# A fourth ring place for streamed weights, in exchange for one kept piece

**Trace summary.** How to read it: one execution, slowest core, us unless ns; L and a number is a source line. 1 busy time by engine, 2 the same in 40 slices (tenths; PEclk the granted TensorE clock), 3 DMA queues, 4 the chain that set the end, 5 groups by cost and what they waited for, 6 DMA issues and landing times. The chain is left out here.

```text
span 675.3 us, 12970 instructions
## 1 busy us (share of the span) xinstructions
PE 652.1 (97%) x5696; PEld 341.5 (51%) x5696; DVE 319.9 (47%) x666; ACT 96.6 (14%) x164; POOL 78.5 (12%) x93
## 2 busy tenths in 40 slices
PE   9999999999999999999998998999999999899996
PEld 4488888864545545555455433433433443244442
DVE  2796558742875587556756611020120102011897
ACT  2302011122310000000002120102011201110221
POOL 1020010000012331133213000000000000030222
PEclk9999999999999999999999999999999999999999
DMA  8960000044149231031229899969998997999943
GB/s 328 418 234 1 3 2 1 1 172 173 65 172 430 116 126 63 4 121 63 99 83 386 316 404 424 414 250 419 380 354 330 343 360 262 403 338 379 413 173 125
DMA packets 28424, 154.43 MB, mean 229 GB/s; under 512 B 3696, under 2 KB 4944, under 8 KB 15440
## 3 DMA queue, kind: packets, MB, share of 16 engines
q1 hardware_dynamic: 24192, 144.58, 55.3%
q10 hardware_dynamic: 4176, 9.01, 3.6%
HBM read 141.53 MB, written 12.06 MB: 227 GB/s over the span
## 5 line engine op out<-in xcount | busy, mean ns | idle before, releaser
L1716 PE MATMUL ps<-mem 128*32 128x512 f32 x1024 | 131.0, 593 | 1.7 <-ACT mem L599 1.7
L1602 PE MATMUL ps<-mem 128*128 128x512 f32 x256 | 113.5, 594 | 0.0
L1425 PE MATMUL ps<-mem 128*128 128x256 f32 x448 | 100.2, 382 | 0.0
L599 ACT ACTIVATE mem<-ps 128x512 f32<-128x512 f32 (+1 forms) x83 | 45.6, 560 | 365.1 <-PE ps L1383 227.1
L1425 PEld LDWEIGHTS ps<-mem 128*128 128x128 f32 x448 | 84.1, 190 | 12.4 <-issue 1.0
L1397 PE MATMUL ps<-mem 128*128 128x512 f32 x192 | 86.3, 597 | 0.0
L1262 DVE TENSOR_TENSOR mem<-ps,mem 128x512 f32<-128x512 f32 x16 | 11.1, 691 | 143.5 <-PE ps L1716 135.8
L1602 PEld LDWEIGHTS ps<-mem 128*128 128x128 f32 x256 | 47.1, 190 | 52.5 <-issue 52.1
L1838 PE MATMUL ps<-mem 128*32 128x256 f32 x1024 | 65.4, 380 | 3.7 <-DMA mem<-in_L_ffn_d_w_dram 3.6
L1826 PE MATMUL ps<-mem 128*32 128x512 f32 x512 | 64.0, 594 | 4.3 <-DMA mem<-in_L_ffn_d_w_dram 4.2
L520 POOL TENSOR_TENSOR mem<-mem 128x1 f32<-128x1 f32 (+3 forms) x26 | 18.9, 727 | 397.8 <-DVE mem L1235 195.5
(11 more groups left out here) (163 smaller groups left out, 519.3 us busy)
## 6 DMA issues: line engine op xcount, KB each, us to landing
mem<-in_L_ffn_d_w_dram SPq DMA_DIRECT2D x82, 1024.0 KB, 7.4
mem<-in_x_dram SPq DMA_DIRECT2D x2, 2048.0 KB, 19.4
mem<-in_xT_dram SPq DMA_DIRECT2D x2, 2048.0 KB, 25.5
mem<-in_WqT_dram SPq DMA_DIRECT2D x4, 1024.0 KB, 24.7
mem<-in_WoT_dram SPq DMA_DIRECT2D x1, 4096.0 KB, 12.5
mem<-in_x_dram SPq DMA_DIRECT2D x8, 512.0 KB, 3.5
mem<-in_L_ffn_agg_w_dram SPq DMA_DIRECT2D x4, 1024.0 KB, 6.6
mem<-in_L_ffn_gate_w_dram SPq DMA_DIRECT2D x1, 4096.0 KB, 16.9
```

The costliest lines, as they stand in the source:

```text
L599: return nc.scalar.activation(dst, src, ACT.Copy)
L1425: last = nc.tensor.matmul(to, w[:, k, :], xs[:, k, :], start=k == 0, stop=k == QUAD - 1)
L1602: last = nc.tensor.matmul(bank(2 + n), oT[:, g, k, :], woT[:, k, n * BANK:(n + 1) * BANK], start=(k == 0), stop=(k == KD - 1))
L1716: last = nc.tensor.matmul(bank(4 + n)[r, :], zT[:, k, r], gw[:, k, n * BANK:(n + 1) * BANK], start=(k == 0), stop=(k == KD - 1))
```

**Starting point.**

| what | value |
|---|---|
| time, median of 3 (lowest to highest) | 676.28 us (675.59 to 681.8) |
| profiled execution: time | 677.17 us |
| profiled execution: span | 675.3 us |
| TensorE (PE) busy | 652.1 us, 97% of the span |
| VectorE (DVE) busy | 319.9 us, 47% |
| ScalarE (ACT) busy | 96.6 us, 14% |
| GpSimd (POOL) busy | 78.5 us, 12% |
| HBM read / written | 141.53 MB / 12.06 MB |
| mean granted TensorE clock | 0.999 |

**Task.**

```python
x_norm = layer_norm(x, in_gamma, in_beta)
thought = x_norm[:, -1, :] @ agg_w + agg_b          # 32 rows, agg_w is 1024 x 1024
for _ in range(4):                                  # four refinement steps
    t = layer_norm(thought, pn_gamma, pn_beta)
    t = gelu(t @ d1_w + d1_b)                       # d1_w is 1024 x 4096
    thought = thought + (t @ d2_w + d2_b)           # d2_w is 4096 x 1024
broadcast = (thought @ bc_w + bc_b)[:, None, :]     # bc_w is 1024 x 1024
gate = sigmoid(x @ gate_w + gate_b)
out = layer_norm(x + gate * broadcast, out_gamma, out_beta)
```

**Modification.** The second place of the old key and value weights (R_WKV + SLOT), which held the kept piece q = 4, becomes the fourth place of the ring. The kept pieces become 14: q = 29 is streamed in every step, and the kept pieces from q = 4 to q = 27 move on to the place that the next kept piece had. All four pieces of agg go through the ring, so agg has no place of its own; that place, which was filled with q = 20 during step 0, is now filled with q = 18 ahead of it. The four pieces of bc are each asked for behind one streamed piece of the last step (q = 11, 21, 23, 26), where before one was asked for behind q = 10 and three behind the last streamed piece.

```diff
-        agg_last = shaped(take(SLOT, R_WO + 3 * SLOT), j=2, n=D)
...
-        ring = [take(SLOT, R_T + (1 + i) * SLOT) for i in range(3)]
-
-        resident = [take(SLOT, R_WKV + i * SLOT) for i in range(2)] + [take(SLOT, R_O + i * SLOT) for i in range(4)] \
+        ring = [take(SLOT, R_T + (1 + i) * SLOT) for i in range(3)] + [take(SLOT, R_WKV + SLOT)]
+
+        resident = [take(SLOT, R_WKV)] + [take(SLOT, R_O + i * SLOT) for i in range(4)] \
             + [take(SLOT, R_WO + i * SLOT) for i in range(4)] \
             + [take(SLOT, R_BC), take(SLOT, R_U + 6 * D), take(SLOT, R_BC + SLOT), take(SLOT, R_U + 2 * D)]
...
-        bc_slot = resident[0:2] + resident[6:8]
+        bc_slot = resident[0:1] + resident[5:8]
...
-        RESIDENT_Q = [2, 4, 5, 8, 9, 12, 14, 16, 18, 20, 22, 24, 27, 29, 30]
+        RESIDENT_Q = [2, 4, 5, 8, 9, 12, 14, 16, 18, 20, 22, 24, 27, 30]
+        BC_AT = [11, 21, 23, 26]
...
-            for m in (1, 2):
+            for m in range(1, AGG):
                 sp.dma_start(shaped(ring[m], j=2, n=D), agg_w[m]).then_inc(slot_in[m], 16)
             sp.dma_start(gw, gate_w).then_inc(gw_loaded, 16)
-            for r in range(2):
-                load_resident(r, res_wkv)
+            load_resident(0, res_wkv)
...
-            sp.dma_start(agg_last, agg_w[AGG - 1]).then_inc(agg_loaded, 16)
-            load_resident(5, res_o)
-            for r in (6, 7, 8):
+            load_resident(4, res_o)
+            for r in range(5, LATE):
                 load_resident(r, res_wo)
...
-            load_resident(10, res_one[10])
+            load_resident(9, res_one[9])
...
-            m = AGG - 1
+            m = AGG
             for step in range(STEPS):
                 for q in STREAMED_Q:
                     sp.wait_ge(slot_used, m - RING + 1)
...
                     if step == 0 and q == 7:
                         sp.wait_ge(c_full, 2 * G)
                         store_x2(G - 1)
-                        load_resident(9, res_one[9])
                     if step == 0 and q == 11:
                         sp.wait_ge(h_ready, G)
+                        load_resident(10, res_one[10])
+                    if step == 0 and q == 15:
                         load_resident(11, res_one[11])
-                    if step == 0 and q == 15:
-                        load_resident(12, res_one[12])
                     if step == 0 and q == 19:
                         sp.wait_ge(x2_stored, 16 * G)
                         sp.wait_ge(zv_ready, 2)
-                        load_resident(13, res_one[13])
+                        load_resident(12, res_one[12])
...
-                    if step == STEPS - 1 and q == 10:
-                        load_bc(0)
+                    if step == STEPS - 1 and q in BC_AT:
+                        load_bc(BC_AT.index(q))
...
-            for n in range(1, AGG):
-                load_bc(n)
...
-            for n in range(AGG - 1):
+            for n in range(AGG):
                 streamed(n)
                 used.one(rows_product(n, shaped(ring[n], j=2, n=D)))
-            pe.wait_ge(agg_loaded, 16)
-            rows_product(AGG - 1, agg_last).then_inc(agg_full, 1)
...
```

More of the change, by code:

```diff
@@ L189, in build @@
         parted_at = [0, D, D + BANK, D + BANK + W4, SLOT]
-        bc_slot = resident[0:2] + resident[6:8]
+        bc_slot = resident[0:1] + resident[5:8]
         RING, RES = len(ring), len(resident) + 1
         assert R_STATE + 2 * 2 * BT * 48 + 2 * P == R_U + 8 * D
+        LATE = 9
         D1P = 2 * KD
@@ L279, in build @@
         res_wkv, res_o, res_wo = sem("res_wkv"), sem("res_o"), sem("res_wo")
-        res_one = {r: sem(f"res_one{r}") for r in range(9, RES)}
+        res_one = {r: sem(f"res_one{r}") for r in range(LATE, RES)}
         zv_ready, zr_ready = sem("zv_ready"), sem("zr_ready")
@@ L288, in build @@
         x2_stored = sem("x2_stored")
-        agg_loaded, agg_full = sem("agg_loaded"), sem("agg_full")
         old_loaded, zx_loaded = sem("old_loaded"), sem("zx_loaded")
@@ L345, in used_to @@
             assert q in STREAMED_Q
-            return AGG - 1 + step * len(STREAMED_Q) + STREAMED_Q.index(q) + 1
+            return AGG + step * len(STREAMED_Q) + STREAMED_Q.index(q) + 1
         def piece_source(q):
@@ L413, in _ @@
                 sp.wait_ge(y_full, 4 * i)
-                load_resident(1 + i, res_o)
+                load_resident(i, res_o)
             sp.wait_ge(y_full, 2 * G)
-            sp.dma_start(agg_last, agg_w[AGG - 1]).then_inc(agg_loaded, 16)
-            load_resident(5, res_o)
-            for r in (6, 7, 8):
+            load_resident(4, res_o)
+            for r in range(5, LATE):
                 load_resident(r, res_wo)
@@ L1251, in _ @@
                 level(l)
-            dve.wait_ge(agg_full, 1)
+            dve.wait_ge(slot_used, AGG)
             then(tt(th, bank(6)[:, 0:W4], packed["agg_b"], ALU.add))
@@ L1777, in _ @@
             pe.wait_ge(a_free, turned_thought)
-            for n in range(AGG - 1):
+            for n in range(AGG):
                 streamed(n)
                 used.one(rows_product(n, shaped(ring[n], j=2, n=D)))
-            pe.wait_ge(agg_loaded, 16)
-            rows_product(AGG - 1, agg_last).then_inc(agg_full, 1)
-            arrival = {RESIDENT_Q[0]: (res_wkv, 32), RESIDENT_Q[2]: (res_o, 64), RESIDENT_Q[6]: (res_wo, 48)}
-            for r in range(9, RES):
+            arrival = {RESIDENT_Q[0]: (res_wkv, 16), RESIDENT_Q[1]: (res_o, 64), RESIDENT_Q[5]: (res_wo, 64)}
+            for r in range(LATE, RES):
                 arrival[RESIDENT_Q[r]] = (res_one[r], 16)
```

**Predicted.** TensorE was taken to set the pace in the four refinement steps, with the weight stream close behind. 676.3 - 5 (streamed-piece waits) - 1.2 (broadcast wait) + 1 (new waits) = 671 us, range 667 to 676 us.

**Outcome.** The edit hardly moved the run time (-0.42%).

| what | before | changed |
|---|---|---|
| median of 16 runs each (lowest to highest) | 678.5 us (675.59 to 681.8) | 675.5 us (673.21 to 677.92) |
| ratio to before, 95% interval | | 0.9958 (0.9942 to 0.9973) |
| profiled execution: time / span | 677.17 / 675.3 us | 674.09 / 672.3 us |
| TensorE (PE) busy | 652.1 us | 652.7 us |
| HBM read | 141.53 MB | 144.67 MB |

The change makes the kernel faster by 0.42%, 2.9 us. (The median of before is 678.5 us over all 16 runs; 676.28 us was that of the first three.) The 3.1 MB more that are read are four more streamed pieces of 1.05 MB, one in each step, less the one kept piece that was loaded once.

A forecast was written before the change was run, and what follows sets the result against it.

The forecast's parts named there:

- What bounds the stretch: Four refinement steps: TensorE sets the pace, the weight stream follows close behind; TensorE loses 9.0 us in all to transfers.
- Streamed pieces asked for earlier, one kept piece less in step 0: Refinement steps: earlier requests and, in step 0, less competition remove about 5 of 7.8 us of waits before streamed pieces.
- Three more megabytes, hidden: Steps 1 to 3 and the prefetch: 3 MB more fit, with 338 GB/s asked for and 423 GB/s reached.
- The other side of the prediction: Refinement steps: if transfers are the true limit, 3 MB cost 2.5 us each, giving 684 us; slower by over 1%: 0.05.
- 1.2 us saved before the broadcast, and everything behind it only moves: End of step 3: weights asked for among the last streamed pieces remove the 1.2 us wait; everything after only moves.
- The bc pieces among the last streamed ones: End of step 3: the broadcast's pieces among five streamed ones of the last seven cost about 1 us of new waits.

**Why the prediction had the way right and the size wrong.**

The prediction was 671 us from 676.28, a gain of 0.8%, and the kernel gained 0.42%. The direction held, and the size was nearly double of what came; the median of 675.5 us lies at the upper end of the range. The main cause of the measured outcome: the longer ring, by its earlier requests, is worth about 10 us, and the new place of the broadcast's weights (the four pieces of bc) in the queue takes about 7 us of them back. With the last three of the four bc pieces asked for behind the last streamed piece again, and all else as changed, the kernel took 668.01 us against 678.23 us before (ratio 0.9856); with the four bc pieces moved alone and the old ring of three it took 685.1 us (ratio 1.0093). The prediction had a gain of 5 us for the first part, and for the second 1.2 us saved less 1 us lost. The first gain was about twice as large and the second a loss; the two errors have opposite signs, and so it is luck that the measured time still falls into the range.

**What bounds the stretch.** The prediction said that TensorE sets the pace and the stream follows close behind, with 9.0 us of stops to be had. That held: with the last three bc pieces behind the stream, 1.3 us of stops are left, and the profiled span falls from 675.3 us in the kernel before to 666.1 us, by 9.2 us. That is more than the 7.7 us of stops that went, at least in part because the listed idle time leaves out a part of each delay: the 1.62 us stop at 409.44 us of the kernel before is a gap of 1.80 us in its timeline, from 407.64 us where the next product was due.

**Streamed pieces asked for earlier, one kept piece less in step 0: 5 of 7.8 us expected.** The mechanism was right and the size too small. Of the 7.8 us of stops before streamed pieces 1.1 us is left in step 0 of the changed kernel and nothing in steps 1 and 2; the new stops at the end of step 3 have another cause, told below. The gain comes from the earlier request: with four places, but each streamed piece asked for only when a ring of three would have asked, and three bc pieces behind the stream, the kernel took 680.59 us, slower than before (678.23 us), against 668.01 us without that hold. The kept piece less in step 0 is a small part: step 0 gained 4.0 us with the three bc pieces behind the stream, and 1.3 us of them came without the earlier request.

**Three more megabytes, hidden.** With the earlier request this held too. Steps 1 and 2 of the changed kernel move 380 and 373 GB/s (the kernel before 361 and 338) and show no stop before a weight. The other side of the prediction, 684 us by transfers that nothing hides, did not come. The Trainium skill, "DMA: Bandwidth & Descriptors", section "Where 436 GB/s comes from", puts the ceiling of the ports at 435 GB/s and says that for transfers from HBM a limit of about 358 GB/s per core binds, which is a stack's 716 GB/s divided by two cores. Step 0 of the changed kernel, on the one core that runs, moved 414 GB/s over 64 us: this agrees with the ceiling, and not with that limit.

**1.2 us saved before the broadcast, and everything behind it only moves.** The stop went, but the new place of the bc pieces was not needed for it: with three of them behind the stream again it did not come back. In that kernel they were asked for 12 us before use, from 601.63 us on with the product at 613.57 us. From that product to the end of the span it takes 52.5 us, and the changed kernel takes 52.5 us too.

**The bc pieces among the last streamed ones: 1 us expected. This is the step that failed.** It cost 6.7 us: 5.1 us of gaps before the streamed pieces q = 25, 26 and 29, and 1.6 us at half clock. The prediction took the room of the transfers from the average of a whole step: 338 GB/s in step 2 of the kernel before, where 423 GB/s were reached in a crowded stretch. At the end of step 3 there was less room. In the kernel before (DMA share and GB/s are the last two columns):

```profile
core 0: us, PE busy (x) PEld busy (x) DVE busy (x) ACT busy (x) POOL busy (x), PEclk, DMA share, GB/s
585.00:600.00 15.00, 15.00 (x172) 6.12 (x176) 2.67 (x4) 1.75 (x3) 2.47 (x3) 1.00 0.97 359
600.00:612.00 12.00, 11.82 (x176) 5.29 (x168) 0.00 (x0) 0.00 (x0) 3.62 (x3) 1.00 0.97 344
```

Up to the 405 GB/s that the changed kernel reached, these 27 us had room for about 1.4 MB more (an estimate from these rows: 27 us at 405 less 352 GB/s, their mean), and three pieces of bc are 3.1 MB. With the longer ring the earlier requests take that room as well. In the kernel with three bc pieces behind the stream again the transfers ran, in the same columns, at

```profile
570.00:585.00 15.00, 15.00 (x144) 4.60 (x136) 0.69 (x1) 1.23 (x2) 0.00 (x0) 1.00 1.01 408
585.00:600.00 15.00, 15.00 (x212) 7.44 (x208) 2.67 (x4) 1.75 (x3) 6.08 (x5) 1.00 1.00 403
```

and in the changed kernel at 406 and 405 GB/s, so it is not the rate that changed but whose bytes came first. Three pieces of 1.05 MB that nobody needs before 619.76 us take 3 x 1.05 MB / 405 GB/s = 7.8 us of that rate, ahead of pieces that are needed at once. Seven streamed pieces asked for there landed in 11.9 us (median) instead of the 6.1 us of the kernel that asks for three bc pieces behind them. The ring's places are a reserve of time, and the bc pieces used it up.

**The clock.** The prediction had no term for it. After two gaps of 1.55 and 2.02 us within 5 us the granted clock fell from 1.00 to 0.50, that is from 2.4 to 1.2 GHz, for about 3.3 us. The Trainium skill, "TensorE: Matmul & The Clock Gate", "Part 1: The HAM clock gate", describes a gate that passes either all pulses or half of them; the 0.50 here agrees. In three of the 16 executions of the changed kernel the mean clock was 0.999, as in the profiled execution of the kernel before, and 0.997 or less in the others, so this part probably does not come in each.

**What to carry to other kernels.**

Requests on a busy queue should stand in the order in which their data is needed: a load that is asked for early because its place is free delays every load behind it that is needed sooner. Judge the room for an extra transfer at the moment it would run, by the rate of that stretch against the rate that was reached, and not by the average of the stage. The busy share of the DMA engines alone does not tell it: from 600 to 612 us it was 0.97 at 344 GB/s in the kernel before, and 0.97 at 395 GB/s with the longer ring and three bc pieces behind the stream. When one change has several parts, price and time each alone: here the longer ring earned about 10 us and the new place of the bc pieces lost about 7, and the total hid both.

**What was not expected of the hardware.**

A pair of short stops can cost more than its idle time. In the changed kernel two gaps of 1.55 and 2.02 us were followed by about 3.3 us at a granted clock of 0.50, 1.6 us more. With the bc pieces moved alone and the old ring, the clock fell to 0.50 behind stops of 1.98 and 1.80 us, 3 us apart. Stops 5 us apart left it at 1.00: 0.91 and 1.62 us in step 0 of the kernel before, and 1.01 and 2.19 us in step 3 of the kernel with the bc pieces moved alone. What decides between the two outcomes is not shown.
